# Adding a scaled bias by an accumulating DMA, and starting the first expert block ahead of the block table, in an attention and mixture-of-experts kernel

**Profile.** The page is one execution under the profiler, slowest core; times in us unless marked ns, Lnnn a source line. Parts: engine busy times, 40 slices in busy tenths (PEclk is TensorE's granted clock), DMA queues, the critical chain, the costliest instruction groups (busy, mean ns, idle before and its releaser), DMA issues.

```text
span 819.3 us, 13504 instructions
## 1 busy us (share of the span) xinstructions
PE 784.2 (96%) x4478; PEld 669.9 (82%) x4478; DVE 458.3 (56%) x1100; ACT 323.6 (39%) x529; POOL 310.9 (38%) x318
## 2 busy tenths in 40 slices
PE   5999999997799999999999999999999999999995
PEld 3878878876589889898989889888989889897985
DVE  4767889877665546435643643464365446434341
ACT  3454455544154334414442532363253334423240
POOL 2222556556735052343225052504324062343323
PEclk9999999997699999999999999999999999999998
DMA  9501222223858146243713453355237132232212
GB/s 362 199 10 47 99 98 98 99 105 132 260 139 203 43 72 152 62 84 79 204 37 63 127 119 67 74 153 110 47 73 203 41 51 40 38 59 54 47 32 23
DMA packets 44669, 82.04 MB, mean 100 GB/s; under 512 B 5778, under 2 KB 28634, under 8 KB 44354
## 3 DMA queue, kind: packets, MB, share of 16 engines
q0 software_dynamic: 16576, 26.30, 16.8%
q1 hardware_dynamic: 21124, 36.20, 13.8%
q10 hardware_dynamic: 6912, 18.88, 7.9%
HBM read 55.64 MB, written 26.10 MB: 100 GB/s over the span
## 4 chain that ended last, share of the span: by engine, by line
PE 83%; DVE 7%; issue 3%; POOL 2%; ACT 1%; DMA 1%; DVEq 0%; SPq 0%; POOLq 0%; ACTq 0%
PE ps L597 44%; PE ps L609 21%; PE ps L496 4%; PE ps L581 2%; PE ps L633 2%; PE ps L549 2%; PE ps L486 1%; DVE st L863 1%; PE ps L468 1%; PE ps L456 1%; POOL xg L1252 1%; PE ps L541 1%; PE ps L648 1%; DVE X L1031 1%; DMA rows<-xg 1%
## 5 line engine op out<-in xcount | busy, mean ns | idle before, releaser
L1312 POOL DMA_INDIRECT out<-ysb,rowid x67 | 106.3, 1586 | 321.7 <-DVE ysb L1177 285.1
L597 PE MATMUL ps<-xhi,whi 128*128 128x512 f32 x512 | 160.9, 395 | 0.6 <-issue 0.6
L810 ACT ACTIVATE sg<-ps 128x512 f32<-128x512 f32 x128 | 76.6, 599 | 214.5 <-PE ps L597 214.5
L597 PE MATMUL ps<-xhi,wlo 128*128 128x512 f32 x512 | 161.1, 396 | 0.0
L597 PE MATMUL ps<-xlo,whi 128*128 128x512 f32 x512 | 160.7, 395 | 0.0
L1160 DVE TENSOR_TENSOR hf<-ps,sg 128x512 f32<-128x512 f32 x128 | 88.6, 692 | 123.0 <-ACT sg L810 123.0
L609 PE MATMUL ps<-whi,hhi 128*128 128x256 f32 x512 | 144.7, 283 | 0.0
L609 PE MATMUL ps<-wlo,hhi 128*128 128x256 f32 x512 | 143.6, 280 | 0.0
L609 PE MATMUL ps<-whi,hlo 128*128 128x256 f32 x512 | 143.4, 280 | 0.0
L1149 DVE TENSOR_TENSOR hlo<-hf,hhi 128x512 fp32r<-128x512 f32 x128 | 88.5, 691 | 69.9 <-ACT hhi L789 69.9
L597 PEld LDWEIGHTS ps<-xlo,whi 128*128 128x128 f32 x512 | 96.1, 188 | 23.6
(11 more groups left out here) (190 smaller groups left out, 941.8 us busy)
## 6 DMA issues: line engine op xcount, KB each, us to landing
raw<-we ACTq DMA_DIRECT2D x48, 384.0 KB, 4.1
rows<-xg SPq DMA_DIRECT2D x20, 512.0 KB, 3.8
raw<-we SPq DMA_DIRECT2D x16, 384.0 KB, 5.9
xg<-padt SPq DMA_DIRECT2D x8, 532.0 KB, 7.2
out<-X SPq DMA_DIRECT2D x8, 512.0 KB, 4.4
modb<-modscr SPq DMA_DIRECT2D x8, 384.0 KB, 3.9
X<-x SPq DMA_DIRECT2D x1, 2560.0 KB, 18.4
X<-x SPq DMA_DIRECT2D x3, 512.0 KB, 11.6
```

What stands on the lines that cost most here:

```text
L597: mm = pe.matmul(ps[f % 2 * 2 + n_][:, :], a[:, at:at + P], b_[:, k, :], start=(k == 0 and a is hi and b_ is xhi), stop=(k == KH - 1 and b ...
L810: act.activation(sg[:, f % 2, :], ps[f % 2 * 2][:, :], ACT.Silu).then_inc(sg_r, 1)
L1312: pool.indirect_dma_start(out, bass.IndirectOffsetOnAxis(ap=rowid[:, t:t + 1], axis=0), ysb[:, t, :], None, bounds_check=B * S - 1, oob_is ...
```

**Timings so far.**

- time, median of 3 runs: 821.9 us (821.79 to 823.38)
- the profiled execution: time, span: 821.07 us, 819.3 us
- mean granted TensorE clock: 0.981
- PE, weight load of PE, DVE, ACT, POOL busy: 96%, 82%, 56%, 39%, 38%
- chain that ended last, by engine: PE 83%, DVE 7%, issue 3%, POOL 2%, ACT 1%, DMA 1%

**Reference program.**

```python
h = _layernorm(x) * (1 + ca) + sa
x = x + ga * _L0_attn_ref(h, ...)          # ends with: return ctx @ out_w.T + out_b
h = _layernorm(x) * (1 + cb) + sb
x = x + gb * _L0_ffn_ref(h, ...)
# _L0_ffn_ref
logits = x @ gate_w.T
routing_weights, selected = phi_routing(logits)        # two of the 8 experts, and their weights
wte = zeros.at[arange(T)[:, None], selected].add(routing_weights)
for e in range(E):                                     # E = 8, F = 1024
    h = silu(x @ w1[e].T) * (x @ w3[e].T)
    out = out + wte[:, e:e + 1] * (h @ w2[e].T)
```

**Change tried.** The scaled bias is stored to memory once, repeated four times, and POOL adds it to the residual `X` of each batch with a DMA that accumulates (`add_bias`, one batch ahead, after that batch has been normed for the first time); the bias matmuls, `gao` and `both` go. The block table becomes two words of packed counts. Each engine writes the first block of an expert ahead of reading that expert's counts, so that the first block of expert 0 does not wait for `tab_r`. The turn of the first rows no longer waits for the last routing, but for the last use of its PSUM bank, and the first block waits for six chunks of low weights and not eight. SyncE loads the first rows after two chunks of the next expert's weights and not after six. The second norm of the last batch comes later on ScalarE, and the numbers of `keep_busy` matmuls change.

The diff (lines that only rename arguments, tile and semaphore declarations, and most of the old table are left out):

```diff
@@ -34,6 +34,7 @@
 WC = 3 * KH * F // NCH
+UPC = -(-2 * KH * F // WC)
 EPS = 1e-5
@@ -52,6 +53,7 @@
         "half": np.full((P, NJ), -0.5),
+        "place": np.tile(64.0 ** (np.arange(E) % 4), (P, 1)),
     }
@@ -88,19 +90,26 @@
-def experts(eng, tab, expert):
-    def blocks(v, full, tails):
-        again = ((v >> 2) & 15).with_bounds(min_val=0, max_val=B * S // BLK - 1)
-        return again, v & (NT - 1), full + tails, full * NT + tails
-    v = [eng.value_load(tab[0:1, m:m + 1], min_val=0, max_val=32 * 32 * 4096 - 1) for m in range(E // 2)]
-    for m in range(E // 2):
-        full, tails = v[m] >> 17, (v[m] >> 12) & 31
-        again, tail, g0, t0 = blocks(v[m], full, tails)
-        expert(2 * m, 0, True, again, tail, g0, t0)
-        expert(2 * m + 1, 1, m < E // 2 - 1, *blocks(v[m] >> 6, full + again + 1, tails + tail))
+def experts(eng, tab, tab_r, expert):
+    words, place = [], [0, 0]
+    def counts(e):
+        if not words:
+            eng.wait_ge(tab_r, 1)
+            for n in range(2):
+                words.append(eng.value_load(tab[0:1, n:n + 1], min_val=0, max_val=64 ** 4 - 1))
+        left = (words[e // 4] >> (6 * (e % 4))) & 63
+        again = (left >> 2).with_bounds(min_val=0, max_val=B * S // BLK - 1)
+        tail = left & (NT - 1)
+        if e < E - 1:
+            place[0] = eng.snap(place[0] + again + 1 + tail, min_val=1, max_val=64)
+            place[1] = eng.snap(place[1] + left + NT, min_val=NT, max_val=E * CAP // P)
+        return again, tail
+    for e in range(E):
+        expert(e, e % 2, e < E - 1, lambda: counts(e), *place)
@@ -115,7 +124,7 @@
         modscr = nc.dram_tensor("modscr", [B, 3 * D], F32, kind="Internal").ap()
-        gaoscr = nc.dram_tensor("gaoscr", [2, B, D], F32, kind="Internal").ap()
+        gaoscr = nc.dram_tensor("gaoscr", [B, NJ * D], F32, kind="Internal").ap()
         gbscr = nc.dram_tensor("gbscr", [B, D], F32, kind="Internal").ap()
...
@@ -330,20 +335,17 @@
-            sp.wait_ge(mc_v, 14)
+            sp.wait_ge(mc_v, 12)
             sp.dma_start(modscr, modr[:, 0:3, :]).then_inc(mc_st, 16)
             sp.dma_start(gbscr, modr[:, 4, :]).then_inc(mc_st, 16)
-            sp.dma_start(gaoscr[0, :, :], gaoh[:, :].bitcast(F32)).then_inc(mc_st, 16)
-            sp.dma_start(gaoscr[1, :, :], gaol[:, :].bitcast(F32)).then_inc(mc_st, 16)
-            sp.wait_ge(mc_st, 64)
+            sp.dma_start(gaoscr.rearrange("b (j d) -> b j d", j=NJ), modr[:, 3:4, :].broadcast_to([B, NJ, D])).then_inc(mc_st, 16)
+            sp.wait_ge(mc_st, 48)
             load_mod(0, 0)
-            sp.wait_ge(gao_z, 1)
-            sp.dma_start(gao[0:2, :, :].bitcast(F32), gaoscr).then_inc(gao_ld, 16)
             sp.wait_ge(mb_ld, 16)
@@ -377,7 +379,7 @@
-            refill(0, NCH - 2)
+            refill(0, 2)
@@ -385,6 +387,7 @@
                 load_rows(0, 0)
+            refill(2, NCH - 2)
             sp.wait_ge(pad_r, 1)
@@ -393,10 +396,10 @@
             refill(NCH - 2, NCH)
-            sp.wait_ge(tab_r, 1)
-            def expert(e, half, more, again, tail, g0, t0):
+            def expert(e, half, more, counts, g0, t0):
+                again, tail = counts()
                 for s in scat_end:
...
@@ -520,9 +523,9 @@
                 if not cur and not prv and old:
-                    keep_busy(8)
+                    keep_busy(10)
                     ranks()
-                    keep_busy(8)
+                    keep_busy(2)
                 if nxt:
@@ -544,22 +547,21 @@
                         o = ps[2 + n][:, j % 2 * D:(j % 2 + 1) * D]
-                        pe.matmul(o, both[:, :], gao[:, bass.ds(i, 1), :], start=True, stop=False)
                         for k in range(KH):
-                            mm = pe.matmul(o, gT[:, k, j * P:(j + 1) * P], owg[:, k, :], start=False, stop=(k == KH - 1))
+                            mm = pe.matmul(o, gT[:, k, j * P:(j + 1) * P], owg[:, k, :], start=(k == 0), stop=(k == KH - 1))
                     mm.then_inc(o_ps, 1)
                     pe.wait_ge(owg_r, i + 1)
-                    if isinstance(i, int) and i == 0:
-                        pe.wait_ge(gao_ld, 16)
                     project(0)
                     keep_busy(18)
+                if prv and not cur:
+                    keep_busy(10)
                 if prv:
@@ -577,13 +579,15 @@
                 for k in range(KH):
+                    if isinstance(g, int) and g == 0 and k:
+                        pe.wait_ge(rp_l, (B - 1) * 4 + 2)
                     for t in range(NT):
-            def expert(e, half, more, again, tail, g0, t0):
-                hi, lo, full = whi[half], wlo[half], again + 1
-                hold(pe, wp_l, (e + 1) * NCH)
+            def expert(e, half, more, counts, g0, t0):
+                hi, lo = whi[half], wlo[half]
+                hold(pe, wp_l, (e + 1) * NCH if e else UPC)
@@ -650,13 +654,14 @@
-                with pe.Fori(0, full) as k_:
-                    g = g0 + k_
+                def block_(g, t0, first):
                     pe.wait_ge(xh_r, g + 1)
                         up(g, f)
-                    pe.wait_ge(y_r, t0 + k_ * NT + 1)
+                    pe.wait_ge(y_r, t0 + 1)
                     turn(g + 1)
+                    if first and not e:
+                        pe.wait_ge(wp_l, NCH)
                     for t in range(2):
@@ -664,15 +669,20 @@
                         down(g, t, range(NF))
+                block_(g0, t0, True)
+                again, tail = counts()
+                full = again + 1
+                with pe.If(again > 0):
+                    with pe.Fori(1, full) as k_:
+                        block_(g0 + k_, t0 + k_ * NT, False)
                 with pe.If(tail > 0):
-            pe.wait_ge(sl_r, B)
             turn(0)
-            keep_busy(4)
-            pe.wait_ge(tab_r, 1)
-            experts(pe, tab, expert)
+            keep_busy(3)
+            experts(pe, tab, tab_r, expert)
@@ -757,7 +767,8 @@
                     high_chunks((1, 2))
-                    second_norm(B - 1, 1 - q)
+                if last and i == B:
+                    second_norm(B - 1, q)
                 if prv:
@@ -769,8 +780,6 @@
-            act.wait_ge(sl_r, B)
             def turned(g):
@@ -779,10 +788,9 @@
             turned(0)
-            act.wait_ge(tab_r, 1)
             act.wait_ge(x1_st, 16 * B)
-            def expert(e, half, more, again, tail, g0, t0):
+            def expert(e, half, more, counts, g0, t0):
@@ -835,8 +843,9 @@
+                block_(g0, True)
+                again, tail = counts()
                 full = again + 1
-                block_(g0, True)
                 with act.If(again > 0):
...
@@ -885,11 +894,8 @@
             dve.tensor_copy(trib[:, :], C[:, CW["before"][0]:CW["before"][0] + 2 * P]).then_inc(ini, 1)
-            dve.memset(both[:, :].bitcast(F32), 0.0).then_inc(ini, 1)
+            dve.tensor_copy(tokf[:, :], c("token")).then_inc(ini, 1)
             dve.wait_ge(ini, 2)
-            dve.tensor_copy(both[0:2, :], c("ones")[0:2, :])
-            dve.tensor_copy(tokf[:, :], c("token")).then_inc(ini, 1)
-            dve.wait_ge(ini, 3)
             dve.wait_ge(scat, 16)
@@ -914,10 +920,6 @@
                 dve.tensor_tensor(modr[:, 3, :], modr[:, 0, :], ob[0:B, :], ALU.mult).then_inc(mc_v, 1)
-                dve.wait_ge(mc_v, 12)
-                dve.tensor_copy(gaoh[:, :], modr[:, 3, :]).then_inc(mc_v, 1)
-                dve.wait_ge(mc_v, 13)
-                dve.tensor_tensor(gaol[:, :], modr[:, 3, :], gaoh[:, :].bitcast(F32), ALU.subtract).then_inc(mc_v, 1)
@@ -1026,6 +1028,7 @@
             def residual(i):
+                dve.wait_ge(xb_r, i * 16 + 16)
                 for n in range(2):
@@ -1106,32 +1109,7 @@
             dve.tensor_copy(tab[:, 2 * E:3 * E], base[:, :]).then_inc(pad_r, 1)
-            tlink(dve.tensor_tensor(tabf[:, 0, :], base[:, :], c("region"), ALU.subtract))
-            tlink(dve.tensor_scalar(tabf[:, 1, :], tabf[:, 0, :], float(P - 1), None, ALU.add))
-            tlink(dve.tensor_copy(tabi[:, :], tabf[:, 1, :]))
...
-            left = tabf[:, 2, :].rearrange("p (m h) -> p m h", h=2)
-            sums = tabf[:, 1, :].rearrange("p (m h) -> p m h", h=2)[:, :, 0]
-            tlink(dve.scalar_tensor_tensor(tabf[:, 3, 0:E // 2], sums, 64.0, left[:, :, 1], ALU.mult, ALU.add))
-            dve.scalar_tensor_tensor(tab[:, 0:E // 2], tabf[:, 3, 0:E // 2], 64.0, left[:, :, 0], ALU.mult, ALU.add)\
-               .then_inc(tab_r, 1)
-            for n in range(6, NCH):
-                low_chunk(n)
-            dve.wait_ge(tab_r, 1)
             dve.wait_ge(x1_st, 16 * B)
@@ -1142,7 +1120,18 @@
-            def expert(e, half, more, again, tail, g0, t0):
+            tlink(dve.scalar_tensor_tensor(tabf[:, 1, :], base[:, :], float(P - 1), c("region"), ALU.add, ALU.subtract))
+            tlink(dve.tensor_copy(tabi[:, :], tabf[:, 1, :]))
```

(31 more changed lines are left out.)

**Forecast.** The prediction took the tensor engine (PE), busy 96% of the span, to bound the kernel nearly everywhere. Start, batches and handover summed to 8 - 3.8 - 7.6 = -3.4, so 818.5 us, range 811.5 to 824.5.

**Effect.** New time over old: 1.0052, so slower.

The changed kernel takes 826.09 us (median of 7 runs, 824.97 to 829.39) against 821.9 us before (7 runs, 821.57 to 823.46): a ratio of 1.0052, 95% interval 1.0035 to 1.007. Its profiled execution took 825.92 us with a span of 823.9 us, 4.6 us more than the span before.

A forecast was written before the change was run, and what follows sets the result against it.

The forecast's parts named there:

- The start: Before batch 1: GpSimd's wait for the stores delays the root, ScalarE's query copy and PE; 6.4 us idle plus 1.7, +8.
- The batches: In the batches: 32 bias matmuls of 0.12 us each go, the accumulating DMA has time to land; -3.8 us.
- The handover: From the last routing to the experts: they start near 213.5 and not at 222.25; with its losses, -7.6 us.
- -8.7, +1.7, +1, -0.6 and +1: At the handover, in order: earlier expert start, experts warming the clock, split block's branches, earlier norm chain, VectorE's table.
- the way to a slower kernel: Before the last transposes: ten dummy matmuls delay the last routing 4.3 us, start loses 1.5 more; 824.3 us; slower 0.21.
- a cold clock: At the start of the experts: they must warm the clock themselves, +1.7 us.
- branches: In the first expert block: branches of the split block cost about +1 us.
- the table under the first block: In the first expert block: VectorE builds the table under it, one more us lost.

**Why the prediction was wrong.**

**The outcome.** The prediction was 818.5 us, a gain; the measured time is 826.09 us. The kernel is slower because GpSimd waits for the stored modulation rows ahead of the root of batch 1 (the reciprocal root for its layer norm), which does not need them. That wait released the root at 27.48 us where it had run at 19.55, PE stood idle 7.71 us and then ran at half its clock for some 4 us: 9.76 us lost by the time the transposes of batch 1 began (39.10 against 29.34). With that one wait moved behind the root the changed kernel took 816.24 us; with that wait alone added to the kernel before, that one took 831.19 us against 821.99 us. The loss and its cause are shown from both sides.

**The start: mechanism right, size short.** The prediction saw this wait and put it at +8 us: stores done at about 26, 6.4 us of idle, 1.7 us for the clock. Measured: the repeated store of the scaled bias alone took 0.88 us to issue (24.66 to 25.54), and SyncE's load, which waits for the same stores, began at 27.23 us and not sooner than the 26.72 of before. So the idle was 7.71 us, and the rest of the 9.76 us, 2.05 us, goes to the matmuls at half clock. The term was 1.8 us too small.

**The batches: PE alone does not set the pace. This is the step that failed most.** The prediction took 32 bias matmuls of 0.12 us off the end, -3.8 us, because PE was busy nearly all the time. It was worth 0.35 us. Each of the first three steps got about 0.47 us shorter (17.14 to 16.65, 20.37 to 19.93, 20.54 to 20.07 us). The steps from the fourth on stayed at 21.1 to 21.3 us: by then VectorE also routes a batch in each of them, and is busy 18.5 of 21.1 us. The waits of PE in two such steps, first before (87.39 to 129.53 us) and then after (95.75 to 138 us; who waits, for whom, us in total, times, longest):

```profile
PE ps L516 <- DVE chst L933: 0.2, 1, 0.2
```

```profile
PE ps L519 <- DVE chst L935: 1.1, 2, 0.8
PE ps L551 <- ACT gT L757: 0.2, 1, 0.2
```

What PE no longer computes it now waits for: 1.1 us on VectorE's statistics (`chst`), for which it waited 0.2 us before. The last two attention steps together grew by 0.76 us; in them PE waits 0.60 us for VectorE's mask of chosen experts (`mk`). With the accumulating bias alone the kernel before took 821.63 us against 821.99 us, and the interval (0.9974 to 0.9997) leaves out the 3.8 us. That PE is 98% busy in a step (20.75 of 21.08 us) had hidden how close VectorE is: 18.73 us busy there. That VectorE sets the pace is read from these traces; no run shortened its work. In one of the two steps before (87.39 to 108.47 us) the chain that ended last also runs some 7.5 us through GpSimd's scatters and root (92.42 to 99.89), so GpSimd may share in it, and what made the later steps grow is not separated.

**The handover: right in kind, 2.8 us too much, 2.0 of them by a slip in the sum.** The prediction had -7.6 us; the traces show -4.82 us. Its own terms, -8.7, +1.7, +1, -0.6 and +1, add up to -5.6 us; it wrote -8.6 for the first four, which give -6.6. The terms themselves were 0.8 us off in all, because their misses nearly cancel:

- From the counts of the last routing to the first expert matmul it expected 1.9 us, and 2.95 us were measured (10.67 before): a gain of 7.72 and not 8.7 us.
- It had the last routing 0.6 us earlier. It came 0.86 us later: the ten new dummy matmuls ran at half clock, 4.48 us (206.26 to 210.74), and held up transposes whose rows were ready at 207.2. The prediction named this only as the way to a slower kernel. With the wait behind the root and these ten taken out, the first block began 3 us earlier than with the wait moved alone, but the time, 815.61 us against 816.24 us, did not fall by a difference that the runs settle.
- It set 3.7 us against the gain for a cold clock, branches and the table under the first block; the first block grew by 2.04 us. The clock was at 0.97 from the start of the block, and the branches show no cost (from the transposes of the second block to the end both kernels need 574.4 us). The table, with two pieces of low weights that VectorE makes behind it, held VectorE's first product back by 0.5 us (it began at 229.54, ScalarE's part was ready at 229.03) without a wait of PE. More than half was one that the prediction did not have: 1.15 us for the rows of the second block, which cannot be loaded before the last batch is scattered (the last scatter landed at 241.06, the rows at 249.37). Up to the second block the chain that ended last runs through these scatters, and not through the start of the first block.

**The sum.** Predicted 8 - 3.8 - 7.6 = -3.4 us; measured 9.76 - 0.35 - 4.82 = +4.6 us by the spans of the two profiled executions (4.2 us by the medians). Of the 8 us between them 3.45 lie in the bias matmuls, 1.76 in the start, 0.78 in the terms of the handover and 2.0 in their adding up. Rightly added, the prediction would have been -1.4 us, 820.5 us: still a gain, and still too low. What made the kernel slower in the first place is the wait: even with the full 3.8 us from the bias matmuls, the measured start and handover would leave it 1.1 us slower.

**What to carry to other kernels.**

A wait belongs directly ahead of the instruction that needs it: everything behind it in that engine's program waits too. Here one wait too early held up work for another batch, and moving it was worth 9.85 us. Before counting a saving on the busiest engine, look in that very step how near the next engine is to the limit; here, with VectorE busy for 18.5 us of a 21.1 us step, 0.35 of 3.8 us reached the end. When a block is started earlier, follow the first thing that comes after it from elsewhere, here the scattered rows of the second block: it sets how much of the head start is left.

**What was not expected of the hardware.**

After short waits at the same place the clock fell in one kernel and stayed in another. In the changed kernel with the wait behind the root and without the ten dummy matmuls, PE waited 2.17 us for the rows of the second block, and the granted clock was 0.57 from 240 to 244 us: up to 243.8 most matmuls stood 0.21 us apart, at 1.2 GHz, and behind that 0.12 us, at 2.4 GHz. With the wait moved alone PE waited 1.36 us there, and the clock stayed at 1.00 from 240 to 244 us, with the next matmuls 0.12 us apart. The accumulating DMA itself is short: 512 KB from GpSimd's queue took 0.99 us to issue and 5.2 us to land (median), well inside a step of 20 us.
